# A two-layer graph network: node phase in steps of two groups, x added by an accumulating transfer, biases added by GpSimd

## What was changed

The node phase works in steps of two groups (1024 rows, 98 steps), with PSUM as four tiles of two banks. The lists of edges are loaded whole into SBUF, laid out by the host, and indirect transfers take their indices from there. x is normalized with relu by ScalarE; gamma and beta are applied by VectorE in two operations per tile; x is added to the result by a transfer from DRAM that accumulates into SBUF, issued by GpSimd. The output biases are added by GpSimd: `upd_b2` to the normalized x in place, after its transposes, and `b2b` to x1 in place, after it is stored. One batch of statistics in each step holds nodes and edges (36 columns). Carries between the rows of the lists go through TensorE in place of DRAM. The edges of layer 0 take one of two steps. The second phase does what it did.

```diff
-        n_x, n_xn, n_x1 = take(4), take(4), take(8)
+        n_x, n_x1 = take(4), take(4)
+        n_xn, n_t, n_x1n, n_out = take(2), take(2), take(2), take(2)
...
-        bank = [ctx.enter_context(nc.psum_tensor(f"bank{k}", big, F32)) for k in range(8)]
+        psT, psU, psV, psD = (ctx.enter_context(nc.psum_tensor(f"ps{k}", [P, PAIR], F32)) for k in "TUVD")
...
-                sp.dma_start(dstc[:, :, :], dst_cols.rearrange("g p j -> p g j")).then_inc(edge_lists_in, 16)
+            sp.dma_start(dstc[:, :, :], dst_cols).then_inc(lists_in, 16)
+            sp.dma_start(srcc[:, :, :], src_cols).then_inc(lists_in, 16)
...
-                    sp.dma_start(srcidx[r][:, :], idx_cols(src_cols, f)).then_inc(a_idx_in[r], 16)
-                    sp.dma_start(dstidx[r][:, :], idx_cols(dst_cols, f)).then_inc(a_idx_in[r], 16)
...
-                pe.matmul(ps[:, :], ones3[:, :], bias_rows[:, bias, :], start=True, stop=False)
...
+            def norm(b, first, n, dst, src, func=ACT.Relu):
+                r = b % 2
+                for j in range(n):
+                    c = first + j
+                    last = act.activation(tile(dst, j), tile(src, j), func,
+                                          bias=an.shift[r][:, c:c + 1], scale=an.rstd[r][:, c:c + 1])
...
+                    norm(p - 2, X, PAIR_TILES, n_xn[p % 2], n_x[p % 4]).then_inc(N["xn"], 1)
...
+            def affine(b, first, n, t, dst, z, z_done, zb):
+                r = b % 2
+                for j in range(n):
+                    c = first + j
+                    last = dve.scalar_tensor_tensor(out=tile(t, j), in0=tile(t, j), scalar=an.mean[r][:, c:c + 1],
+                                                    in1=gamma_b, op0=ALU.subtract, op1=ALU.mult)
+                    if j % TILES == TILES - 1:
+                        last.then_inc(z, 1)
+                for j in range(n):
+                    c = first + j
+                    if j % TILES == 0:
+                        dve.wait_ge(z, z_done - (n - 1 - j) // TILES)
+                    last = dve.scalar_tensor_tensor(out=tile(dst, j), in0=tile(t, j), scalar=an.rstd[r][:, c:c + 1],
+                                                    in1=beta_b, op0=ALU.mult, op1=ALU.add)
+                last.then_inc(zb, 1)
...
-                    norm(node_norms, b.ring(2), 0, n_xn[g.ring(4)], n_x[g.ring(4)]).then_inc(N["xn"], 1)
...
-                    dve.tensor_tensor(tiles(n_xb[g.ring(4)]), tiles(n_x[g.ring(4)]), beta_b.unsqueeze(1).broadcast_to([P, TILES, P]),
-                                      ALU.add).then_inc(N["xb"], 1)
...
+                    affine(p, T, PAIR_TILES, n_t[p % 2], n_x1[p % 4], N["z"], 2 * (p + 1), N["zb"])
...
+                    dve.tensor_tensor(n_t[p % 2][:, :], n_xn[p % 2][:, :], psD[:, :], ALU.add).then_inc(N["t"], 1)
+                    dve.wait_ge(N["t"], p + 1)
+                    last = stats(an, s, T, PAIR_TILES, n_t[p % 2])
...
+                    dve.wait_ge(n_x1_in[p % 4], landed(p, 4))
+                    last = stats(an, s, X1, PAIR_TILES, n_x1[p % 4])
...
-                    over_tiles(n_scaled[s], n_that[s], gamma_b, ALU.mult).then_inc(N["scaled"], 1)
...
-                    pool.tensor_tensor(n_x1[g.ring(8)][:, :], n_scaled[s][:, :], n_xb[g.ring(4)][:, :], ALU.add
-                                       ).then_inc(N["x1"], 1)
...
+            def add_in(dst, src, semaphore):
+                pool.dma_start(dst, src, accum_op=ALU.add).then_inc(semaphore, 16)
+
+            def add_row(t, row, n):
+                return pool.tensor_tensor(tiles(t), tiles(t), row.unsqueeze(1).broadcast_to([P, n, P]), ALU.add)
...
+                    pool.wait_ge(N["zb"], p + 1)
+                    add_in(n_x1[p % 4][:, :], node_rows(x, p), n_x1_in[p % 4])
...
+                    add_row(n_x1[p % 4], b2b_b, PAIR_TILES).then_inc(N["x1b"], 1)
...
+                    add_row(n_xn[p % 2], upd_b2_b, PAIR_TILES).then_inc(N["hb"], 1)
```

More of the change, by code:

```diff
@@ L31, with landed @@
 GROUP = TILES * P
+PAIR_TILES = 2 * TILES
+PAIR = 2 * GROUP
 LN_EPS = 1e-5
 NO_ROW = 1 << 20
[L36 to L89, removed]
+X, T, X1, XS, XD, ET, NORM_COLS = 0, 8, 16, 24, 28, 32, 36
+def landed(i, ring=1, dmas=1):
+    return 16 * dmas * (i // ring + 1)
 def build(nc, x, edge_attr_T, src_cols, dst_cols, next_cols, dst_rows, prev_rows,
-          bias_columns, bias_rows_f, free_rows, msg_W1, msg_W2, upd_W1, upd_W2, W1a, W1b, W2a, W2b, out):
+          bias_columns, free_rows, msg_W1, msg_W2, upd_W1, upd_W2, W1a, W1b, W2a, W2b, out):
     n_nodes, D = x.shape
-    NG = -(-n_nodes // GROUP)
-    EG = src_cols.shape[0]
+    NP = -(-n_nodes // PAIR)
+    EG = src_cols.shape[1]
     n_edges = EG * GROUP
-    assert D == P and NG > 12 and EG >= 8
+    assert D == P and NP > 12 and EG >= 8
     x1_table = nc.dram_tensor("x1_scratch", [n_nodes + n_edges, D], F32, kind="Internal").ap()
@@ L128, in build @@
         eps = sb("eps", [P, 1])
-        free_b = sb("free_b", [P, 3, P])
-        gamma_b, beta_b, b2b_b = (free_b[:, k, :] for k in range(3))
+        one = sb("one", [1, 1])
+        free_b = sb("free_b", [P, 4, P])
+        gamma_b, beta_b, b2b_b, upd_b2_b = (free_b[:, k, :] for k in range(4))
         msg_W1s = sb("msg_W1s", [P, 3, P])
@@ L195, in build @@
[L195 to L202, removed]
@@ new lines, in build, with row_room @@
+        a_xsn, a_mT, a_uT = a_room[14:17]
+        a_t, a_same = sb("a_t", [P, GROUP]), sb("a_same", [P, GROUP])
+        def row_room(k, dt=F32):
+            return sb(f"row{k}", [EG, GROUP], dt)[:, :]
+        half = [room[k // 2][:, (k % 2) * GROUP:(k % 2 + 1) * GROUP] for k in range(54)]
+        v_half = 2 * room.index(n_v0T[0])
+        o_half = 2 * room.index(n_out[0])
+        samer, count, through, count2, ones_r, zeros_r, count3, rcount = (
+            half[k][0:EG, :] for k in (v_half, v_half + 1, v_half + 2, v_half + 3,
+                                       v_half + 4, v_half + 5, v_half + 6, v_half + 7))
@@ L241, in build @@
[L241 to L252, removed]
@@ new lines, in build @@
+        lists_in, next_in, rows_in = map(sem, ("lists_in", "next_in", "rows_in"))
+        ident_ready, iota_ready, const_ready, b2a_ready = map(sem, ("ident_ready", "iota_ready", "const_ready", "b2a_ready"))
+        L = sems("lists", "idx same scan ends carry carry_col count rcount same_out counts_out rcount_out map_out")
+        W = sems("folded", "pe dve rows_in")
+        S = sems("batch", "stats link var sd norms")
+        N = sems("n", "xn hb x1b hT_ps hT u_ps uT d_ps t z zb x1n h1T_ps h1T v0_ps v1_ps v0T v1T o_ps out")
@@ new lines, in build @@
+        n_x_in, n_x1_in, n_x1_stored = (slot_sems(f"n_{w}", 4) for w in ("x_in", "x1_in", "x1_stored"))
+        n_out_stored = slot_sems("n_out_stored", 2)
+        A = sems("a", "hb xsn xdn sd_ps sdT m_ps mT sum u_ps uT o_ps t z zb new")
+        a_xs_in, a_attr_in, a_stored = (slot_sems(f"a_{w}", 2) for w in ("xs_in", "attr_in", "stored"))
+        a_xd_in = slot_sems("a_xd_in", 4)
+        a_same_in, a_counts_in = sem("a_same_in"), sem("a_counts_in")
+        map_set, map_got = slot_sems("map_set", 4), slot_sems("map_got", 4)
@@ new lines, in _ @@
+            sp.dma_start(prevr, prev_rows).then_inc(rows_in, 16)
+            for s in range(FIRST, END):
+                k = s // 2
+                if s == -1:
+                    sp.wait_ge(iota_ready, 2)
+                    sp.dma_start(row_map.rearrange("(p c) o -> p (c o)", p=P), own_row[:, :]).then_inc(L["map_out"], 16)
+                    sp.wait_ge(L["same"], 1)
+                    sp.dma_start(same_d, samer).then_inc(L["same_out"], 16)
+                if s == 0:
+                    sp.wait_ge(W["dve"], 8)
+                    for r in range(6):
+                        sp.dma_start(msg_upd_rows[r:r + 1, :], msg_upd_parts[:, r % 3, :]).then_inc(W["rows_in"], 16)
+                    sp.wait_ge(L["count"], 3)
+                    sp.dma_start(counts_d[0], counts_hi).then_inc(L["counts_out"], 16)
+                    sp.dma_start(counts_d[1], counts_lo).then_inc(L["counts_out"], 16)
+                    sp.wait_ge(L["same_out"], 16)
+                    sp.wait_ge(L["counts_out"], 32)
+                if s == 2:
+                    sp.wait_ge(L["rcount"], 2)
+                    sp.dma_start(rcount_d, rcount).then_inc(L["rcount_out"], 16)
+                p = s + 4
+                if p >= 2 and pair(p):
+                    load_x(p)
+                e = k + 1
+                if s % 2 == 0 and edge(e) or s == FIRST:
+                    for e in ((0,) if s == FIRST else (e,) if e else ()):
+                        if edge(e - 2):
+                            sp.wait_ge(A["m_ps"], e - 2 + 1)
+                        sp.dma_start(a_attrT[e % 2][:, :], edge_attr_T[:, e * GROUP:(e + 1) * GROUP]
+                                     ).then_inc(a_attr_in[e % 2], 16)
+                e = k
+                if s % 2 == 0 and edge(e):
+                    if edge(e - 1):
```

(158 more changed lines are left out.)

1253 lines of the change are left out of this document (528 added, 725 removed).

## What the kernel has to compute

```python
h = relu(layernorm(x))                                        # per row
# layer 0
messages = relu(concat(h[src], h[dst], edge_attr) @ msg_W1 + msg_b1) @ msg_W2 + msg_b2
aggregated = segment_sum(messages, dst)
u = relu(concat(h, aggregated) @ upd_W1 + upd_b1)
updated = u @ upd_W2 + upd_b2
x = x + layer_norm(h + updated) * gamma + beta
# layer 1
h = relu(layernorm(x))
m = relu(concat(h[src], edge_attr) @ W1a + b1a) @ W1b + b1b
agg = segment_sum(m, dst) / max(count(dst), 1)
x = x + relu(concat(h, agg, u[0]) @ W2a + b2a) @ W2b + b2b
```

## Where the time went without the edit

| what | value |
| --- | --- |
| time, median of 3 | 2548.54 us |
| profiled execution: time | 2547.43 us |
| profiled execution: span | 2544.9 us |
| mean granted TensorE clock | 0.982 |
| TensorE busy | 2363.4 us (93%) |
| VectorE busy | 2257.5 us (89%) |
| ScalarE busy | 1633.7 us (64%) |
| GpSimd busy | 1994.5 us (78%) |
| moved by DMA | 300.88 MB, 118 GB/s |

### Profiler output for the unedited kernel

How to read it: one execution, slowest core, us unless ns; L and a number is a source line. 1 busy time by engine, 2 the same in 40 slices (tenths; PEclk the granted TensorE clock), 3 DMA queues, 4 the chain that set the end, 5 groups by cost and what they waited for, 6 DMA issues and landing times.

```text
span 2544.9 us, 41584 instructions
## 1 busy us (share of the span) xinstructions
PE 2363.4 (93%) x11377; PEld 1448.4 (57%) x11377; DVE 2257.5 (89%) x7877; ACT 1633.7 (64%) x3585; POOL 1994.5 (78%) x1772
## 2 busy tenths in 40 slices
PE   2699999999999999999999999999996999999997
PEld 1366566566556656656655655655654555555554
DVE  4899999999999999999999999999994777667764
ACT  1477777777777777777777777777775333433332
POOL 2778888888888887788888888888865888888876
PEclk8699999999999999999999999999998999999999
DMA  9234333433433433433334334334333444434442
GB/s 78 85 105 123 125 110 121 127 110 118 127 110 118 127 111 119 125 111 119 125 111 125 119 116 127 113 118 129 112 102 107 146 131 135 138 125 134 134 132 79
DMA packets 295154, 300.88 MB, mean 118 GB/s; under 512 B 122695, under 2 KB 175445, under 8 KB 294924
## 3 DMA queue, kind: packets, MB, share of 16 engines
q1 hardware_dynamic: 254972, 246.57, 32.6%
q0 software_dynamic: 37632, 50.10, 7.1%
q10 hardware_dynamic: 2320, 1.57, 0.2%
HBM read 170.07 MB, written 129.55 MB: 118 GB/s over the span
## 4 chain that ended last, share of the span: by engine, by line
POOL 50%; issue 29%; PE 16%; DMA 2%; SPq 1%; DVE 1%; POOLq 1%; ACT 0%; ACTq 0%; DVEq 0%
POOL room L1057 17%; PE bank L509 12%; POOL room L1054 12%; POOL row_map_scratch L1124 6%; POOL map_rows L1140 6%; POOL room L1080 6%; PE bank L520 3%; POOL out L1064 2%; POOL room L1113 1%; PE bank L503 1%; DMA edge_row_scratch<-edge_row 1%; DMA room<-x_scratch,srcidx 1%; SPq L320 0%; SPq L335 0%; POOLq L278 0%
## 5 line engine op out<-in xcount | busy, mean ns | idle before, releaser
L672 ACT ACTIVATE room<-room,nn_shift,nn_rstd 128x128 f32<-128x128 f32 x1568 | 623.5, 486 | 30.3 <-DVE nn_shift L817 30.3
L1054 POOL TENSOR_TENSOR room<-room,free_b 128x512 f32<-128x512 f32 x343 | 440.5, 1284 | 157.3 <-ACT room L672 152.9
L509 PE MATMUL bank<-room,W2as 128*128 128x512 f32 x1176 | 546.0, 593 | 1.2 <-DVE room L1012 1.2
L520 PE MATMUL bank<-W2bs,room 128*128 128x128 f32 x3920 | 501.7, 281 | 6.1 <-DVE room L1035 4.7
L520 PEld LDWEIGHTS bank<-W2bs,room 128*128 128x128 f32 x3920 | 459.4, 193 | 53.4 <-issue 47.5
L797 DVE BATCH_NORM_STATS2 nn_stats<-room 128x6 f32<-128x128 f32 x2352 | 471.5, 273 | 4.9 <-POOL room L1080 4.7
L659 ACT ACTIVATE room<-bank,b2a_full 128x512 f32<-128x512 f32 x490 | 314.8, 684 | 176.9 <-PE bank L509 176.9
L659 ACT ACTIVATE room<-bank,cols 128x512 f32<-128x512 f32 x392 | 263.6, 685 | 254.1 <-PE bank L509 251.7
L658 ACT ACTIVATE room<-bank 128x512 f32<-128x512 f32 x588 | 332.7, 592 | 122.9 <-PE bank L503 121.6
L503 PE MATMUL bank<-ident,room 128*128 128x128 f32 x2352 | 341.8, 275 | 73.0 <-DVE room L823 72.2
L503 PEld LDWEIGHTS bank<-ident,room 128*128 128x128 f32 x2352 | 283.4, 142 | 209.1 <-issue 166.3
(11 more groups left out here) (90 smaller groups left out, 3247.1 us busy)
## 6 DMA issues: line engine op xcount, KB each, us to landing
x_scratch<-room SPq DMA_DIRECT2D x245, 256.0 KB, 3.5
room<-x SPq DMA_DIRECT2D x196, 256.0 KB, 2.8
out<-room SPq DMA_DIRECT2D x196, 256.0 KB, 3.9
room<-edge_attr_T SPq DMA_DIRECT2D x98, 256.0 KB, 3.6
room<-same_scratch SPq DMA_DIRECT2D x98, 256.0 KB, 3.8
room<-x_scratch SPq DMA_DIRECT2D x49, 256.0 KB, 2.9
room<-rcount_scratch SPq DMA_DIRECT2D x49, 256.0 KB
room<-x,srcidx POOLq DMA_INDIRECT x196
```

Of the source, the lines that this page charges most:

```text
L509: last = pe.matmul(ps[:, :], weights[:, row, h * P:(h + 1) * P], part[:, :], start=(k == 0), stop=(k == len(parts) - 1))
L520: last = pe.matmul(tile(ps, j), tile(part, j), weights[:, h, :], start=(bias is None and h == 0), stop=(last_of and (bias is None or j == ...
L672: last = act.activation(tile(dst, j), tile(src, j), ACT.Identity, bias=norms.shift[r][:, c:c + 1], scale=norms.rstd[r][:, c:c + 1])
L1054: return pool.tensor_tensor(tiles(dst), tiles(src), row.unsqueeze(1).broadcast_to([P, TILES, P]), op)
```

## Timing with the edit

Change in run time: +10.7%.

The changed kernel takes 2818.86 us (median of 4; 2817.6 to 2831.27), the kernel before beside it 2548.78 us: ratio 1.107, 95% interval 1.104 to 1.110. It is 270 us slower.

What follows compares the result with a forecast made beforehand. VectorE was taken to bound the node phase (busy 589.93 of 600 us). From the kernel before, 98 steps at 0.35 us less save 34 us and the start about 40 us, giving 2475 us, range 2360 to 2620.

Steps and rivals of the forecast that it cites:

- VectorE would need about 16.9 us: Node phase, VectorE's work per step of two groups after the change: about 16.9 us, against 18.7 us before.
- The wait for the accumulating transfer: Node step: VectorE waits 1.8 us for x to land, 5.8 us with issue against about 4 us of other work.
- a step of 18.7 us: Node phase: VectorE's work plus its wait for x to land make 18.7 us per two groups, against 19.05 us before.
- The saving at the start: First 60 us of the kernel: lists that need no small transfers should save about 40 us.
- GpSimd stays just below: Node step: GpSimd's additions, eight issues with gaps and the new issue make about 18 us, under the step's 18.7 us.
- The way to the other side: Node step: accumulating transfer takes 8 us or more, step 21 us, kernel about 2,700 us; chance of slower 0.36.
- The bias products leave TensorE, which then has more room: Node phase: TensorE, busy 576.26 of 600 us before, loses the bias products; no size given for the room gained.
- the mean, 1.03 us: Node phase, VectorE: each addition of beta counted as 1.03 us of work, two of them removed per two groups.

## Afterwards

### Why the prediction was wrong

The main cause: the two additions of the output biases that the change gives to GpSimd. With them left out alone (the result then lacks these biases), the changed kernel takes 2441.73 us instead of 2818.86 us, and is faster than the kernel before (2543.96 us beside it). Where they stand, they close a ring between two engines that run in order. VectorE begins each step with the output addition, which needs b2b on x1; GpSimd makes that addition only behind eight indirect transfers; and GpSimd's list starts with the transfer of x, for which it waits until VectorE has ended the affine part, just behind the output addition. So GpSimd's list up to the b2b addition and VectorE's output addition and affine part run one after the other: 22.24 us a step where the fuller of the two engines works 17.3 us.

Point by point:

- "VectorE would need about 16.9 us" was right: it worked 17.3 us a step, 1.45 us of it held by GpSimd.
- The wait for the accumulating transfer, forecast as 1.8 us a step, was 1.83 us. The close agreement is partly luck: it was forecast for a step of 18.7 us and measured in one of 22.24 us (without the additions it was 2.2 us). And it was not on the path that set the end: with a 2 KB transfer in its place the kernel took 2813.82 us.
- The saving at the start was seen: adding up the first x1 began some 30 us earlier (at 51.34 us instead of 81.54 us); forecast were about 40 us.
- **The step that failed is "GpSimd stays just below", with "about 18 us".** The work was counted rightly (14.9 us and some 2.4 us of gaps between its transfers), but set beside VectorE's as if the two lists ran side by side. Nothing asked what the end of GpSimd's list is needed for, and what its head waits for. VectorE waited 2.74 us a step for the b2b addition and lost 1.45 us to the upd_b2 additions that ran when its affine part came; GpSimd in turn waited 4.46 us for the affine part. Without the two additions a step took 18.28 us, near the forecast 18.7 us.
- The way to the other side that was named, a transfer of 8 us or more, was not the one: it landed in 5.8 us.
- "The bias products leave TensorE, which then has more room" was true, but TensorE did not set the step: it was busy 482.04 of 600 us in the changed kernel. The products took TensorE 384 ns per 512 columns; the additions take GpSimd 2.36 us per 1024, in the ring.
- The trace before already showed VectorE slowed beside GpSimd's additions. VectorE's addition of beta, with two inputs in SBUF, had a median of 681 ns, but 16 of its 64 ran beside GpSimd's additions and took 1.55 to 2.22 us. The prediction took the mean, 1.03 us, for work:

```profile
L955 DVE TENSOR_TENSOR room<-room,free_b x64: 673/681/2216, 703.8 to 1299.7; 128x512 f32<-128x512 f32 x64
```

Neither of the two other orders tried mends it. With both additions ahead of the indirect transfers the kernel took 2758.27 us: the indirect transfers then ran into the affine part and took up to 5.26 us each in place of 0.98. With one-input operations in the affine part (gamma and beta left out) and the changed order it took 2815.73 us; with both edits 2609.1 us; with a 2 KB transfer besides (x left out), 2456.07 us. The three losses lie in parallel, so that taking away one shows the next. How much of the 377 us is the wait, how much the hold and how much the work itself was not separated: the run meant for that, with the b2b addition at the head of GpSimd's step, took 2865.65 us: in every second step three additions in a row then held the affine part, and in the others the b2b addition waited for the store of x1 (14 times in 600 us). An order that keeps the additions and reaches the time before was not found.

### What to carry to other kernels

When engines run in order, adding up each one's work gives a floor only; before believing it, follow for every engine what its first operation of a step waits for and who waits for its last one, and look for a ring. Work that leaves a busy engine is cheap only if it lands where nobody waits for it: two biases that took TensorE 0.38 us per 512 columns cost more than a tenth of the kernel's time on GpSimd (377 of 2818.86 us). And when one edit that removes a plain wait gives little, make the same edit together with the next suspect, since parallel losses show only in the pair.

### What the runs showed of the hardware

- VectorE and GpSimd held one another in both directions. An affine operation with two inputs in SBUF (median 339 ns) took up to 2.4 us when it met GpSimd's additions, and a run of eight took 7.94 us in place of 2.18 beside three additions. The other way, an indirect transfer's issue took up to 5.26 us during a run of such operations, until they had nearly all ended: single operations of 0.34 us in a row did not let it in. The Trainium skill, "SBUF — State Buffer", section "Who interferes with whom", says that a VectorE instruction with two SBUF inputs contends with a GpSimd instruction that reads SBUF and that the later one is blocked till the other has finished; the traces here agree for the affine operations and the additions (2.4 us).
- An operation with one SBUF input and two columns of scalars (128x128, float32) was held by GpSimd's addition as well (2351 ns), but did not hold the indirect transfers of the map (at most 1.05 us).
- A transfer that GpSimd issues landed later in the runs where the two additions stood behind its issue and ahead of the indirect transfers: 2 KB in 3.6 us instead of 1.9 us (medians of the stretch), and 512 KB, accumulating, in 7.4 us instead of 5.9 us. What delays it was not tried.
